# A graph network on one core: the edge encoder's and edge steps' second matmul on 128 rows, with a different degree look-up

## What was changed

`EARLY` goes from 44 to 40 and `AHEAD` from 53 to 46. The gathers of round 391, which holds no edges, are dropped. The degree look-up swaps its matmul operands, so that its result has edges as rows; DVE picks each chunk's factor by one instruction with `accum_out`, and the matmul with `one_f` and the broadcast of the low digits go. The short bursts of matmuls without use (`busy`, `stream`) go. The encoder's first matmul (`attr_t`, `enc_w0`) and the second matmul of the encoder and of both edge steps read 128 rows instead of 64, and the second writes one PSUM bank a round, two in turn. One copy (`srow_f`) moves from ACT to DVE, and one Sqrt in the setup goes ahead of a wait on copies.

```diff
-EARLY = 44
-AHEAD = 53
+EARLY = 40
+AHEAD = 46
...
-    for n in range(first, FAST_ROUNDS):
+    for n in range(first, FAST_ROUNDS - 1):
         body(n)
...
# edge_lists, DVE
-                    v.scalar_tensor_tensor(picked[r % 2], lo_bc[r % 3][:, :], part_f[:, 0:1],
-                                           z_ps[r % 2][:, :, :].rearrange("p c e -> p (c e)"), ALU.is_equal, ALU.mult).then_inc(picked_ok, 1)
+                    for j in range(8):
+                        at = 8 * r + j
+                        ins = v.scalar_tensor_tensor(unsummed[:, r % 2, j, :], row_f[:, :], lo_e[:, at:at + 1],
+                                                     z_ps[r % 2][:, j // TILES, P * (j % TILES):P * (j % TILES) + P], ALU.is_equal, ALU.mult,
+                                                     accum_out=fac[:, at:at + 1])
+                    ins.then_inc(picked_ok, 1)
...
# edge_lists, PE
-                    for c in range(2):
+                    for j in range(8):
                         for i in range(3):
-                            ins = nc.tensor.matmul(z_ps[r % 2][:, c, :], r_parts[0:NHI, i, :], hi_hot[r % 2][0:NHI, CHUNK * c:CHUNK * c + CHUNK],
-                                                   start=i == 0, stop=i == 2)
+                            ins = nc.tensor.matmul(z_ps[r % 2][:, j // TILES, P * (j % TILES):P * (j % TILES) + P],
+                                                   hi_hot[r % 2][0:NHI, P * j:P * j + P], r_parts[0:NHI, i, :], start=i == 0, stop=i == 2)
...
-                    for j in range(8):
-                        ins = nc.tensor.matmul(fac_ps[k % 2][:, at + j:at + j + 1], picked[r % 2][:, P * j:P * j + P], one_f[:, :],
-                                               start=True, stop=True)
-                    ins.then_inc(fac_ok, 1)
...
# first_layer
-        attr_t = many(2, "attr_t", [64, P])
+        attr_t = many(2, "attr_t", [P, P])
...
-                    if i is None and (n.b == QUAD - 1 if not isinstance(n.m, int) else n.n < 6):
-                        stream(8)
...
# first_layer and edge_step, PE
-                    wait(pe, t_ok, n.back(1))
-                    for c in range(2):
-                        nc.tensor.matmul(y_ps[:, c, 0:TILES * D], one_bf[:, :], b1_parts[:, 0:TILES * D], start=True, stop=False)
+                    wait(pe, t_ok, n.back(2))
+                    y = y_ps[n.half]
+                    nc.tensor.matmul(y[:, :], one_bf[:, :], b1_parts[:, :], start=True, stop=False)
                     for i in range(TILES):
-                        for c in range(2):
-                            q = slice(64 * c, 64 * c + 64)
-                            ins = nc.tensor.matmul(y_ps[:, c, D * i:D * i + D], h[n.half][q, P * i:P * i + P], w_mid[q, q],
-                                                   start=False, stop=i == TILES - 1)
+                        ins = nc.tensor.matmul(y[:, P * i:P * i + P], h[n.half][:, P * i:P * i + P], w_mid[:, :],
+                                               start=False, stop=i == TILES - 1)
```

More of the change, by code:

```diff
@@ L138, in every_round @@
     with pool.If(sort > 0):
-        for n in range(FAST_ROUNDS, MAX_ROUNDS):
+        for n in range(FAST_ROUNDS - 1, MAX_ROUNDS - 1):
             body(n)
@@ L222, in gnn_kernel @@
         dec_b1 = sb("dec_b1", [P, OUT_DIM])
-        enc_w0 = sb("enc_w0", [64, TILES, P])
+        enc_w0 = sb("enc_w0", [P, TILES, P])
         nenc_w0 = sb("nenc_w0", [32, P])
@@ L378, in _ @@
                                   pad_a[:, :]).then_inc(s_at, 16)
+                    act.wait_ge(s_var, 1)
+                    nc.scalar.activation(rinv[:, :], red[:, :], ACT.Sqrt, bias=eps_c[:, 0:1], scale=1.0 / X_DIM).then_inc(s_dev, 1)
                     act.wait_ge(s_cp, 64)
@@ L727, in edge_lists @@
         hi_b = sb("hi_b", [P, P, 2], BF16)
-        digits_c = sb("digits_c", [P, LIST_BLOCKS, 2, P], BF16)
+        high_c = sb("high_c", [P, LIST_BLOCKS, P], BF16)
         hx = sb("hx", [P, P, X_DIM])
@@ L732, in edge_lists @@
         hi_bc = [sb(f"hi_bc{i}", [P, ROUND], BF16) for i in range(3)]
-        lo_bc = [sb(f"lo_bc{i}", [P, ROUND], BF16) for i in range(3)]
-        one_f = sb("one_f", [P, 1])
-        busy = sb("busy", [P, CHUNK], BF16)
+        lo_i, lo_e, fac = sb("lo_i", [P, EARLY * 8], I32), sb("lo_e", [P, EARLY * 8]), sb("fac", [P, EARLY * 8])
+        unsummed = sb("unsummed", [P, 2, 8, P], BF16)
         one_lo = [sb(f"one_lo{i}", [P, most_lo * P], BF16) for i in range(2)]
@@ L779, in rows @@
                     if later(k):
-                        for waited, value in ((rows_f, k), (digits, k)):
+                        for waited, value in ((rows_f, k), (srow_ok, k)):
                             sp.wait_ge(waited, value)
@@ L796, in store_digits @@
                     sp.wait_ge(split_ok, k + 1)
-                    for q in range(2):
-                        sp.dma_start(digit_d[q, per_block * k:per_block * k + per_block, :].rearrange("r (t p) -> (r t) p", p=P),
-                                     digits_c[:, k, q, :]).then_inc(digits_out, 16)
+                    sp.dma_start(digit_d[per_block * k:per_block * k + per_block, :].rearrange("r (t p) -> (r t) p", p=P),
+                                 high_c[:, k, :]).then_inc(digits_out, 16)
                 def spread(r):
                     if r >= 3:
-                        sp.wait_ge(picked_ok, r - 2)
-                    sp.dma_start(hi_bc[r % 3][0:NHI, :], digit_d[1, r:r + 1, :].broadcast_to([NHI, ROUND])).then_inc(bc_in[r % 3], 16)
-                    sp.dma_start(lo_bc[r % 3][:, :], digit_d[0, r:r + 1, :].broadcast_to([P, ROUND])).then_inc(bc_in[r % 3], 16)
+                        sp.wait_ge(hot_ok, r - 2)
+                    sp.dma_start(hi_bc[r % 3][0:NHI, :], digit_d[r:r + 1, :].broadcast_to([NHI, ROUND])).then_inc(bc_in[r % 3], 16)
                 rows(0)
@@ L817, in _ @@
                 store(blocks - 1)
-                sp.wait_ge(digits_out, LIST_BLOCKS * 32)
+                sp.wait_ge(digits_out, LIST_BLOCKS * 16)
                 for r in range(3):
@@ L875, in _ @@
                 v.memset(zeros[:, :], 0.0).then_inc(zero_ok, 1)
-                v.memset(one_f[:, :], 1.0).then_inc(zero_ok, 1)
-                v.memset(busy[:, :], 1.0).then_inc(zero_ok, 1)
                 v.memset(deg[:, :], 0.0).then_inc(zero_ok, 1)
                 v.memset(zero_col[:, :], 0.0).then_inc(zero_ok, 1)
-                dve.wait_ge(zero_ok, 5)
+                dve.wait_ge(zero_ok, 3)
                 dve.wait_ge(base_in, 32)
@@ L909, in body @@
                     v.tensor_scalar(s_hi[:, :], srow[:, :], 7, None, ALU.logical_shift_right).then_inc(digits, 1)
+                    if later(k):
+                        dve.wait_ge(tr_done, k)
+                    v.tensor_copy(srow_f[:, :], srow[:, :]).then_inc(srow_ok, 1)
                     dve.wait_ge(digits, k + 1)
@@ L955, in hot @@
                 def hot(r):
-                    dve.wait_ge(bc_in[r % 3], r // 3 * 32 + 32)
+                    dve.wait_ge(bc_in[r % 3], r // 3 * 16 + 16)
                     if r >= 2:
@@ L964, in pick @@
                     if r >= 2:
-                        dve.wait_ge(fac_ok, r - 1)
-                    v.scalar_tensor_tensor(picked[r % 2], lo_bc[r % 3][:, :], part_f[:, 0:1],
-                                           z_ps[r % 2][:, :, :].rearrange("p c e -> p (c e)"), ALU.is_equal, ALU.mult).then_inc(picked_ok, 1)
+                        dve.wait_ge(picked_ok, r - 1)
+                    for j in range(8):
[4 more added lines that the diff above has]
+                    ins.then_inc(picked_ok, 1)
                 def scale(k):
                     first, last = per_block * k, min(per_block * k + per_block, EARLY)
-                    dve.wait_ge(fac_ok, last)
+                    dve.wait_ge(picked_ok, last)
                     for b in range(QUAD):
@@ L974, in scale @@
                     rows = gr[:, first:last, :, :].rearrange("p r j c -> p (r j) c")
-                    v.tensor_tensor(rows, rows, fac_ps[k % 2][:, 0:8 * (last - first)].rearrange("p (r j) -> p r j", j=1).broadcast_to(
+                    v.tensor_tensor(rows, rows, fac[:, 8 * first:8 * last].rearrange("p (r j) -> p r j", j=1).broadcast_to(
                         [P, 8 * (last - first), X_DIM]), ALU.mult).then_inc(scaled, 1)
+                dve.wait_ge(lists_ok, LIST_BLOCKS)
+                v.tensor_scalar(lo_i[:, :], idx_all[:, 0:EARLY * 8], P - 1, None, ALU.bitwise_and).then_inc(lo_step, 1)
+                dve.wait_ge(lo_step, 1)
+                v.tensor_copy(lo_e[:, :], lo_i[:, :]).then_inc(lo_step, 1)
+                dve.wait_ge(lo_step, 2)
                 hot(0)
@@ L997, in body @@
                     pe.wait_ge(rows_f, k + 1)
+                    pe.wait_ge(srow_ok, k + 1)
                     if later(k):
@@ L1031, in look @@
                         pe.wait_ge(picked_ok, r - 1)
-                    for c in range(2):
+                    for j in range(8):
```

(31 more changed lines are left out.)

42 lines of the change are left out of this document (17 added, 25 removed).

## The program it belongs to

```python
h = relu(layernorm(x))
x = x + agg                       # agg[dst] += (h * out_deg**-0.5)[src], times in_deg**-0.5
h = relu(layernorm(x))
n = ln(mlp(h, node_enc));  e = ln(mlp(edge_attr, edge_enc))     # mlp: silu(x@w0+b0)@w1+b1, width 64
for s in range(2):
    ce = concat([e, n[src], n[dst]])
    e = e + ln(mlp(ce, edge_blk[s]))
    agg = segment_sum(e, dst)
    n = n + ln(mlp(concat([n, agg]), node_blk[s]))
x = x + mlp(n, dec)
```

## Baseline

| what | value |
|---|---|
| median of 3 runs | 12197.94 us |
| profiled execution: its own time / its span | 12234.22 us / 12231.8 us |
| busy: PE / GpSimd (POOL) / DVE / ACT | 78% / 73% / 44% / 44% |
| 2000 to 3000 us (first layer): PE busy, POOL busy, granted clock | 909.31 us, 756.20 us (801 gathers), 0.56 |
| 4500 to 8000 us (first edge step): PE busy, POOL busy, granted clock | 2607.71 us, 2645.79 us (2804 gathers), 0.78 |
| attribute transposes (one a round) in 1000 to 2000 us / 3000 to 4000 us | 109 / 114 |
| first gather of the first edge step | starts at 4331.23 us, 205.38 us after the gather before it |
| 680 to 720 us (end of `edge_lists`) | PE 100% busy at clock 0.50, no gather running |
| 4260 to 4280 us (end of first layer) | clock 0.93 |
| end of the span | last gather lands at 12190.75 us |

### One profiled run, no edit

One profiled execution on the slowest core, in us unless ns is written; L12 is line 12 of the kernel. 1 busy time (PEld: TensorE's weight loads), 2 busy tenths in 40 slices (PEclk: granted clock), 3 DMA queues, 4 the chain that ended last, 5 costly groups with the idle time before them and its releaser, 6 DMA issues. The chain is left out here.

```text
span 12231.8 us, 206351 instructions
## 1 busy us (share of the span) xinstructions
PE 9512.5 (78%) x62224; PEld 6999.0 (57%) x62225; DVE 5436.7 (44%) x10951; ACT 5439.7 (44%) x8544; POOL 8971.4 (73%) x9433
## 2 busy tenths in 40 slices
PE   5889989999999967777777777776667677777776
PEld 4667777777788745555555555554444444444444
DVE  9744444455555534444444444443333333333333
ACT  0024444455555534444444444444444444444444
POOL 6757777777777367777777777776777777777776
PEclk8755555555555577777778777777777777777777
DMA  2222222222222233333333333342222222222222
GB/s 70 69 46 38 39 39 39 38 43 49 48 48 48 46 84 96 94 96 96 94 98 104 103 104 102 104 100 70 69 69 70 69 69 71 72 72 72 73 73 59
DMA packets 1311379, 869.26 MB, mean 71 GB/s; under 512 B 831441, under 2 KB 991442, under 8 KB 1309949
## 3 DMA queue, kind: packets, MB, share of 16 engines
q1 hardware_dynamic: 906914, 580.85, 16.9%
q0 software_dynamic: 301056, 231.81, 10.7%
q10 hardware_dynamic: 102736, 48.45, 1.5%
HBM read 629.10 MB, written 247.05 MB: 72 GB/s over the span
## 5 line engine op out<-in xcount | busy, mean ns | idle before, releaser
L1951 POOL DMA_INDIRECT edge_blk_g<-sender_part,idx_all x6272 | 5919.7, 944 | 2151.5 <-issue 1910.7
L148 POOL DMA_INDIRECT gather_ring<-sender_x,idx_all x2784 | 2631.8, 945 | 919.4 <-issue 843.2
L2007 PE MATMUL edge_blk_hps<-ident,edge_blk_g 128*128 128x128 f32 x6256 | 1224.6, 357 | 1971.1 <-DMA edge_blk_g<-sender_part,idx_all 1970.5
L2007 PEld LDWEIGHTS edge_blk_hps<-ident,edge_blk_g 128*128 128x128 f32 x6256 | 1048.5, 252 | 2723.7 <-DMA edge_blk_g<-sender_part,idx_all 2690.8
L2023 ACT ACT_TABLE_LOAD x1564 | 2006.6, 1283 | 59.3 <-ACTq L1113 31.5
L2095 DVE SCALAR_TENSOR_TENSOR agg<-edge_blk_aggps,vecs,agg 64x64 f32 x1564 | 441.9, 283 | 3073.7 <-PE edge_blk_aggps L1967 2919.0
L2037 ACT ACTIVATE edge_blk_h<-edge_blk_hps,vecs 128x512 f32<-128x512 f32 x782 | 537.2, 687 | 2794.7 <-PE edge_blk_hps L2007 2779.2
L2002 PE MATMUL edge_blk_hps<-edge_blk_oha,edge_blk_win 128*128 128x512 f32 x1564 | 1153.5, 828 | 27.8 <-DMA edge_blk_win<-receiver_part 27.8
L1990 PEld LDWEIGHTS edge_blk_yps<-w_edge_blk,edge_blk_h 64*128 64x128 f32 x12512 | 1011.0, 242 | 243.4 <-issue 243.4
L1990 PE MATMUL edge_blk_yps<-w_edge_blk,edge_blk_h 64*128 64x64 f32 x12512 | 1133.7, 336 | 0.0
L1656 ACT ACT_TABLE_LOAD x782 | 1003.3, 1283 | 274.1 <-PEq L91 260.3
(11 more groups left out here) (275 smaller groups left out, 12122.9 us busy)
## 6 DMA issues: line engine op xcount, KB each, us to landing
edge_blk_e<-edge_state SPq DMA_DIRECT2D x782, 256.0 KB
edge_blk_g<-sender_part,idx_all POOLq DMA_INDIRECT x6272
edge_state<-fl_e SPq DMA_DIRECT2D x391, 256.0 KB
edge_blk_dlb<-local_dst SPq DMA_DIRECT2D x1564, 64.0 KB
edge_state<-edge_blk_new SPq DMA_DIRECT2D x391, 256.0 KB
gather_ring<-sender_x,idx_all POOLq DMA_INDIRECT x2784
edge_blk_win<-receiver_part SPq DMA_DIRECT2D x1564, 16.0 KB
fl_attr<-attr_slots SPq DMA_DIRECT2D x391, 32.0 KB
```

The costliest lines, as they stand in the source:

```text
L148: pool.indirect_dma_start(out=gr[:, n % RING, j, :], out_offset=None, in_=table, in_offset=bass.IndirectOffsetOnAxis(ap=idx_all[:, 8 * n + ...
L1951: pool.indirect_dma_start(out=g[n % QUAD][:, i, 64 * c:64 * c + 64], out_offset=None, in_=ps_d, in_offset=bass.IndirectOffsetOnAxis(ap=idx ...
L2007: ins = nc.tensor.matmul(h_ps[n.half][:, P * i:P * i + P], g[n.b][:, i, :], ident[:, :], start=False, stop=i == TILES - 1)
```

## Expected

Gathers set most of the time, PE the lists' end and first layer. Barrier near 625 us, 345 rounds of 10.0 us and some 45 us end the layer near 4120, 210 us sooner: 12,000 us, range 11,940 to 12,100.

## On the chip

Change in run time: -1.6%.

The kernel after takes 11992.19 us (median of 4 runs, 11990.63 to 11995.24), the kernel before 12203.6 us beside it (4 runs, 12151.58 to 12213.49). The ratio is 0.9836, 95% interval 0.9807 to 0.9864. In a second set it was 11993.14 against 12188.83 us, ratio 0.9848 (0.9819 to 0.9876). So the kernel after takes 196 to 211 us less, about 1.6%. The profiled executions have spans of 12231.8 and 11989.6 us. They differ by 242 us, more than the medians do, because the profiled execution of before lies 36 us over the median of its first three runs. The 12190.75 us in the table of before is where PE goes on once the last gathers with edges have landed; GpSimd still gathers the round without edges then, the last time from 12196.09 us.

A forecast was written before the change was run, and what follows sets the result against it.

The forecast's parts named there:

- the deletion alone: First layer: the bursts, 178 us of PE's work, go, so PE needs about 8.7 us a round, not 9.2.
- the edge steps get no shorter: Edge steps: POOL issues gathers without a break, 10.0 us a round against PE's 7.4, so they keep their length.
- the dropped empty round lies in a wait: End of a pass: round 391 lies in the wait for the last nodes, so dropping it shortens nothing.
- the lists' barrier comes about 110 us sooner, near 625 us: End of lists: look-up 3.0 us a round for 40 rounds, not 5.3 for 44; 120 us against 233.
- PE needs 8.7 us a round even at the low clock: First layer without bursts: PE at 8.7 us a round would end at 4050 us, POOL later at 4075.
- the sum: Barrier near 625 us, 345 rounds of 10.0 us, some 45 us of last rounds and nodes: near 4120 us.
- the first layer ends at 4120 us, 210 us sooner: First layer: POOL ends at 4075 us, plus some 45 us of last rounds and nodes; 4120 instead of 4331.
- the price of the second matmul stays level: Second matmul on 128 rows: 8 instructions a round where 16 were, 722.9 us a pass against 705.9, level.
- The way to the other side: Edge steps: clock falling from 0.78 to 0.5 makes PE 11.6 us a round, about 13,250 us; slower by over 0.5%: 0.04.

The follow-up runs named there:

- the lists alone: Kernel before with setup, look-up, EARLY 40, AHEAD 46 and dropped round as after; first layer with bursts and edge steps as before: 12089.88 us, ratio 0.991.
- the third set: Third of three sets of experiments, each on one chip with its own runs of the kernel before: 12211.58 us in this one.

## Looking back

### Why the prediction was right

The prediction was 12,000 us and the time is 11,992 to 11,993.

The main cause: GpSimd issues 8 gathers a round at 1.25 us in each of three passes. It had to wait for PE at two barriers, and now comes last to the first of them and waits at the second only for the last rounds and nodes. Its wait at the end of the lists fell from 71.3 to 8.2 us and its wait at the end of the first layer from 205.4 to 45.9 us. The first wait fell by the rewrite of the look-up, which takes 113 us instead of 247: PE's 8 matmuls of one column a round, which kept it busy for 140 of the 240 us before the barrier, are gone. That they are what gave the gain, and not the swapped operands, is argued from this and was not run apart. With the lists alone changed, the kernel took 103 us less.

The second wait fell because PE now does a round of the first layer in less than GpSimd's 10.0 us. Either of two parts of the change is enough for that. The bursts of matmuls without use are gone: with those alone taken out of the kernel before, it took 137 us less, and with the first layer back on 64 rows and no bursts the kernel after took 12008.6 us, against 12006 to 12007 for two kernels run beside it that have 128 rows in the first layer's second matmul. And the rows: with the bursts put back beside 128 rows it took 11996.8 us and GpSimd waited 45.7 us, where bursts and 64 rows beside the same lists took 12089.9 us and GpSimd waited 125.5. The prediction credits the deletion alone and prices the rows at nothing.

Point by point:

- That the edge steps get no shorter, because GpSimd gathers there without a break: right. The first edge step took 3950.1 us before and 3950.9 us after. With their second matmul put back on 64 rows, PE was busy 264 us more in 3500 and the span was 11990.2 us instead of 11989.6.
- That the dropped empty round lies in a wait: right. With it put back, GpSimd's waits at the ends of the first layer and of the first edge step are 36 us instead of 46.
- That the lists' barrier comes about 110 us sooner, near 625 us: right in kind, too small. It came 139 us sooner, at 599. An old round of the look-up was 5.6 us and not 5.3, a new one 2.8 and not 3.0, and it starts 5 us sooner.
- That PE needs 8.7 us a round even at the low clock, less than GpSimd's 10.0, once the bursts are gone: this carried the sum, and it is right. Without bursts and on 64 rows, PE did 119 rounds in 1000 us at clock 0.53, 8.4 us each; with the node network between them, in the last 208 rounds, it did 110, 9.1 us each, and still kept up.
- That the first layer ends at 4120 us, 210 us sooner: it ended at 4091.9, 239 us sooner. Of the 28 us between, 26 are those of the lists.
- That the price of the second matmul stays level: right. With the clock low in both (0.53 and 0.58), 119 rounds of it kept PE busy 218.9 us on 64 rows and 208.9 us on 128. The 581.2 us of the kernel after, against 705.9, are at a higher clock.
- The way to the other side, that the edge steps' clock falls to 0.5: it rose instead, from 0.78 to 0.85.

The time came out closer than its terms did, and that is luck. The gain in the trace was 242 us and not the 210 of the sum, but the prediction took the 210 off a median of 12198 us, while the traced execution of before took 12234 us. The two errors, 32 and 36 us, have opposite signs. That the first layer keeps pace even at the low clock was in the sum, and is now measured; that the clock would rise there, to 0.73 to 0.89, and that this alone would have been enough, was not forecast.

### What to carry to other kernels

Find the engine that sets the pace of all stages, here GpSimd with its gathers, and look where it waits at a barrier: besides its own work (9 empty gathers less gave 15.7 us), only what shortens such a wait counts. A barrier that comes sooner is not yet a gain: the lists end 139 us sooner, but beside the new first layer that was worth 71 us, since 7 rounds fewer were gathered ahead. Work put in only to keep a clock up has to be priced on the engine that is the bound: here, on 64 rows, the bursts went with at most 0.04 more of granted clock and took 178 us of PE. Where a gain is claimed for a change of form, run the form and the deletions beside it apart, and each both with and without the other. Here the 128 rows were worth 1 to 2 us with the bursts gone, within the spread, and removed 80 us of GpSimd's wait with the bursts there.

### What the runs showed of the hardware

The granted clock moved with the number of rows that a matmul reads. With the encoder's first matmul on 64 rows instead of 128, the rest of the program and the columns unchanged, the granted clock of 1000 to 2000 us was 0.58 instead of 0.85, and PE was busy 878 us instead of 665. With both matmuls on 64 rows it was 0.53 at 915 us. In the edge steps 64 rows in the second matmul gave 0.78 and 128 rows 0.85. The Trainium skill (TensorE: Matmul & The Clock Gate, What's actually happening) says that activity releases the throttle. Read as PE's busy share in the profile, these traces do not agree: PE was 91% busy at 0.53, which is 1.2 GHz nearly all the time, and 66% busy at 0.85, which is 2.4 GHz most of it. The measurement decides. Why fewer rows go with a lower clock is not shown; the added rows of the encoder's first matmul hold zeros.

A matmul of one column is not cheap. The old look-up's 128x1 matmuls (f32) took 343 ns each, and its 98x512 ones (bf16) 626 ns. The instructions overlap, and by busy time a 128x1 one took 213 ns (139.9 us for 656) and a 98x512 one 454 (108.4 us for 239). Each 128x1 matmul came with a weight load of its own (656, 149.8 us busy), so the price may be that of the loads. The Trainium skill (TensorEngine Tiling, Instruction Overhead) says that a matmul with one column has the latency of one with 60; no run here has one of 60 columns.

Gathers are slower while the one-hots of the lists are made. In 100 to 400 us of the kernel after, while DVE compares bf16 tiles from two SBUF inputs, a gather takes 1233 ns:

```profile
L148 POOL DMA_INDIRECT gather_ring<-normed_x,idx_all x196 | 241.7, 1233 | 59.7 <-issue 59.7
...
L879 DVE TENSOR_TENSOR el_one_lo<-row_bf,el_lo_b 128x2688 bf16<-128x2688 bf16 x72 | 111.7, 1552 | 0.0
```

Behind them, in 480 to 640 us, where DVE does the look-up, a gather from the same table takes 949 ns, and in the edge steps one from another table takes 944 ns:

```profile
L148 POOL DMA_INDIRECT gather_ring<-normed_x,idx_all x39 | 37.0, 949 | 11.9 <-issue 11.9
```

So it is not the table. The Trainium skill (GPSIMD Engine Reference, Specifications) lists that GpSimd shares its SBUF interfaces with VectorE, and names two SBUF inputs as a case of contention. The trace fits that, but no run here changes the one-hots alone, so the cause stays open.

The spread tells the bound. Kernels in which PE at its wavering clock set the first layer varied by 39 to 131 us from run to run (the lists alone 12071 to 12111, before 12117 to 12248 over all sets); the kernel after, where GpSimd sets it, varied by 5 us, and the other kernels that GpSimd bounds by 4 to 18 us. The kernel before without its bursts, where the two are close, varied by 22 us. In the runs of the kernel before, the shortest of the third set (12117 us) had a mean clock of 0.724 and the longest (12239 us) one of 0.710.
